# Reading the edge list in list order: lines of 512 edges, turned by TensorE, in a graph kernel

## The chip, the cores and the metric

The kernel runs on one core of a Trainium2 chip. The metric is the device time of one execution in microseconds (us): before the change 2843.96 us, the median of 3 runs (2843.47 to 2843.97). Engines are named as the profile names them: PE (TensorE), DVE (VectorE), ACT (ScalarE), POOL (GpSimd), SP (SyncE, which here only starts transfers).

## The reference, cut to what matters

A graph of 3125 nodes with 256 features and 50000 edges passes two graph blocks. The edges are sorted by `dst`; `src` and the type (0 to 6) of an edge are random.

```python
_o = jnp.argsort(dst, stable=True)
src = src[_o]; dst = dst[_o]
edge_type_7 = jax.random.randint(..., (50000,), 0, 7)

def graph_conv(x, row, col, etype, W):        # row = src, col = dst
    idx = row * N_EDGE_TYPE + etype
    s = jax.ops.segment_sum(x[col], idx, num_segments=N * N_EDGE_TYPE)
    cnt = jax.ops.segment_sum(ones, idx, num_segments=N * N_EDGE_TYPE)
    return (s / jnp.maximum(cnt, 1.0)[:, None]).reshape(N, N_EDGE_TYPE * C) @ W

# first block: h = conv1(silu(norm(x))); h = conv2(silu(norm(h))); x = layernorm(x + h + x)
# second block: two attention layers over edges grouped by dst (softmax over the edges of a dst),
# relu between them; x = layernorm(x + out)
```

## The kernel before, in words

Nodes are cut into 25 blocks of 128. A convolution is done in the other order than the reference: first a table is made, `feature_table[type * 3200 + node] = h[node] @ W[type]` (a matmul per block, 1792 columns, in four quarters), then for every edge the row of (its type, its `dst`) is fetched and added into its `src` node.

**Chunks.** For that the edges are sorted by the block of their `src`. Each block's edges (about 2048) are cut into chunks of 128, 404 used chunks in 416 places. POOL fetches the 128 rows of a chunk with one indirect transfer (a gather, L791 and L1764), DVE writes a 128x128 matrix that says which row belongs to which node, scaled (`onehot`, L537), PE multiplies it with the rows (L823, L1863), DVE adds the result into the block's part of `acc` (L561). The chunks are added strictly in order 0, 1, 2, and so on.

**Stages**, in order of time: `prepare` (places of the edges), `typed_features` (first table, and beside it the edge codes brought to their places), `first_convolution`, `second_convolution` (statistics, second table, then its gathers), `norm_and_features`, then two times an `attention_pass` with `finish_...` behind it. Between stages all engines wait for each other.

**How places are found (`prepare`, `Placement`).** The edges are loaded as 125 partitions x 400 columns, edge `p * 400 + c` in partition p, column c. `hot_blocks` marks for each of the 25 blocks which edges have their `src` in it (L177); PE counts them by column (L498); DVE runs the sum over the columns (`column_offsets`, L203); PE adds for each block how many edges of the same column stand in lower partitions (L517, L518), and DVE keeps that number where the mark is set (L483). An edge's rank inside its block therefore runs first over columns, then over partitions. `codes` (L183 to L197) packs type, `dst` and lane of an edge into one number, in two halves for the fp16 matmuls.

**How codes reach their places (`typed_features`).** 400 columns are done: 240 (`SPREAD`) by PE with one-hot matmuls (L246, L247), 160 (`SCATTERED`) by POOL with an indirect write of one column (L881). PE also counts types per node (L921). They stand between the table's matmuls (L916), 16 columns to a block. At the end SP fetches the scattered codes (L873) and DVE decodes `take`, the row that each place fetches.

**Second convolution.** DVE also lays out the list by `dst` for the attention (`Windows`: `code` L1503, `count` L1512, `lay_out`, `bring` on POOL L1585, `slide`, `decode`), while PE makes the table. SP stores the table block by block (L1743) and raises `ready` when the store of the block before has landed (L1746). 64 of the chunks have a buffer of their own (`DEEP`). The first 64 gathers of POOL's queue go in 16 rows of up to four (`ROUND`, L1770): before row j, POOL waits until `ready` has reached `need[j]`, a number that `Needs` takes from the data, the highest block of `dst` (plus one) among the edges of that row. Row j of the kernel before is the chunks j, j+17, j+34, j+51 below 64. The chunks left between (16, 33, 50) follow when all 25 blocks are stored, and then all others in order, each group of 8 when its buffers are free. PE begins chunks after its last table matmul. After chunk 319 DVE and PE pause for `Segments` (`PAUSE`, L1812), work for the attention.

## Time and profile before

| | value |
|---|---|
| median of 3 runs | 2843.96 us |
| the profiled execution, its own time | 2845.85 us |
| its span in the trace | 2844.0 us |
| PE, DVE, ACT, POOL busy | 77%, 69%, 37%, 63% of the span |
| gathers of the first convolution, POOL L791 | 416, mean 960 ns |
| gathers of the second convolution, POOL L1764 | 416, mean 960 ns |
| DMA | 319.78 MB, mean 112 GB/s |

The trace is one execution, 1.9 us above the median of the runs; 1.85 us of its own time lie outside the span. The busy shares are averages over stages with different limits, so they say little by themselves. The table of slices of the page shows the stages: POOL is at a steady 7 tenths wherever rows are gathered, and at 0 or 1 in the slices from about 880 to 1060 us, in which the second table is made.

### The profile page before, as it was taken

How to read it: one execution, taken by the hardware profiler on the slowest of the kernel's cores; microseconds unless marked ns; L12 is line 12 of the kernel's file. 1: busy time of each engine (PE TensorE's matmuls, PEld its weight loads, DVE VectorE, ACT ScalarE, POOL GpSimd, SP SyncE). 2: the span in 40 equal slices, each digit the busy share in tenths (PEclk: the TensorE clock that was granted, in tenths of full speed). 3: DMA queues.
4: the chain of work that ended last, by engine and by line, in shares of the span. 5: the costliest groups of instructions: out<-in, count | busy, mean ns of one | idle time of the engine just before them, and what ended most of it. 6: DMA issues, size and time to landing. Idle time of an engine off the chain costs nothing. (4 is left out here: it accounts for less than half of the span.)

```text
span 2844.0 us, 38268 instructions
## 1 busy us (share of the span) xinstructions
PE 2192.4 (77%) x8776; PEld 1404.6 (49%) x8776; DVE 1954.9 (69%) x6198; ACT 1053.9 (37%) x2374; POOL 1802.1 (63%) x1845
## 2 busy tenths in 40 slices
PE   7999766677677982888877668888886688888882
PEld 3555345444344541533333456666664566666661
DVE  8999678767675411855566547777678567777777
ACT  2777530000003420000000266665562656566653
POOL 1777377777772107777777277777774377777760
PEclk7999867788888995965657858888787768778885
DMA  2333233333333443333343254444441344444431
GB/s 83 93 80 92 83 94 105 105 105 105 105 105 99 158 158 106 105 105 105 105 142 106 81 150 131 139 139 131 131 131 39 124 131 139 131 138 132 138 106 45
DMA packets 160698, 319.78 MB, mean 112 GB/s; under 512 B 34558, under 2 KB 100511, under 8 KB 160543
## 3 DMA queue, kind: packets, MB, share of 16 engines
q0 software_dynamic: 85248, 222.41, 28.5%
q1 hardware_dynamic: 73526, 93.74, 9.9%
q10 hardware_dynamic: 1768, 1.83, 0.2%
q8 instruction: 65, 1.06, 0.1%
q14 instruction: 91, 0.74, 0.1%
HBM read 261.24 MB, written 56.44 MB: 112 GB/s over the span
## 5 line engine op out<-in xcount | busy, mean ns | idle before, releaser
L1925 POOL DMA_INDIRECT p_rows<-node_table,by_dst_take x832 | 789.5, 949 | 342.4 <-issue 245.6
L2140 PE MATMUL p_bank<-p_rows,p_hots 128*128 128x272 f32 x1664 | 608.3, 509 | 68.8 <-DVE p_rows L1965 67.2
L1764 POOL DMA_INDIRECT a_rows<-feature_table,by_src_take x416 | 399.3, 960 | 227.3 <-issue 123.1
L1956 DVE TENSOR_TENSOR acc<-acc,p_bank 128x272 f32 x832 | 357.9, 430 | 254.2 <-PE p_bank L2140 120.8
L561 DVE TENSOR_TENSOR acc<-acc,a_bank 128x256 f32 x832 | 348.2, 419 | 255.9 <-PE a_bank L1863 191.5
L791 POOL DMA_INDIRECT a_rows<-feature_table,by_src_take x416 | 399.6, 960 | 163.0 <-issue 119.4
L1863 PE MATMUL a_bank<-a_rows,a_hots 128*128 128x256 f32 x832 | 378.7, 571 | 130.6 <-DMA a_rows<-feature_table,by_src_take 89.5
L2140 PEld LDWEIGHTS p_bank<-p_rows,p_hots 128*128 128x128 f32 x1664 | 374.7, 245 | 186.0 <-issue 78.2
L537 DVE TENSOR_SCALAR a_hots<-col,by_src_local,weight 128x128 f32<-128x128 f32 x848 | 298.4, 353 | 104.5 <-issue 72.4
L823 PE MATMUL a_bank<-a_rows,a_hots 128*128 128x256 f32 x832 | 305.1, 492 | 78.4 <-DMA a_rows<-feature_table,by_src_take 41.8
L1863 PEld LDWEIGHTS a_bank<-a_rows,a_hots 128*128 128x128 f32 x832 | 179.6, 260 | 330.4 <-DVE a_hots L537 180.3
L1965 DVE TENSOR_TENSOR p_rows<-p_rows,p_p_weights 128x512 f32<-128x512 f32 x416 | 276.6, 674 | 0.1
L881 POOL DMA_INDIRECT sorted_codes<-code_i,dest x160 | 192.5, 1203 | 115.7 <-issue 115.7
L2150 PEld LDWEIGHTS p_p_scores<-h,p_columns 128*128 128x128 f32 x1664 | 248.5, 230 | 27.9 <-issue 18.2
L823 PEld LDWEIGHTS a_bank<-a_rows,a_hots 128*128 128x128 f32 x832 | 172.7, 238 | 169.7 <-DVE a_hots L537 92.8
L2080 ACT ACTIVATE p_hots<-col,by_dst_local 128x128 f32<-128x128 f32 x832 | 252.8, 386 | 0.0
L2150 PE MATMUL p_p_scores<-h,p_columns 128*128 x1664 | 238.9, 288 | 17.0 <-ACT p_columns L2095 17.0
L672 ACT COPY a_t_each<-a_t_out 128x224 f32 (+1 forms) x28 | 9.7, 346 | 475.5 <-PE a_t_out L666 475.5
L916 PE MATMUL f_py<-w_sb,f_ht 128*128 128x512 f32 (+1 forms) x400 | 170.0, 547 | 2.0 <-ACT f_ht L888 2.0
L1451 ACT COPY a_seg_node<-a_py 128x512 f32<-128x512 f32 (+1 forms) x7 | 3.7, 556 | 418.1 <-PE a_py L1433 418.1
L1850 PE MATMUL a_py<-a_w_sb,x_sb 128*128 128x512 f32 (+1 forms) x400 | 154.1, 546 | 3.5 <-ACT x_sb L1819 3.5
L2105 ACT ACTIVATE p_old<-p_old,seg_goes_on 1x8 f32<-1x8 f32 x52 | 15.6, 300 | 355.5 <-DVE p_old L2050 355.5
(439 smaller groups left out, 3032.2 us busy)
## 6 DMA issues: line engine op xcount, KB each, us to landing
p_lists<-local_rows SPq DMA_DIRECT2D x52, 512.0 KB
feature_table<-f_y SPq DMA_DIRECT2D x25, 896.0 KB, 4.3
feature_table<-a_y SPq DMA_DIRECT2D x25, 896.0 KB, 4.0
a_rows<-feature_table,by_src_take POOLq DMA_INDIRECT x832, 2.7
p_rows<-node_table,by_dst_take POOLq DMA_INDIRECT x832
node_table<-h SPq DMA_DIRECT2D x10, 660.0 KB
x_sb<-in_x SPq DMA_DIRECT2D x1, 3072.0 KB
sorted_codes<-code_i,dest POOLq DMA_INDIRECT x160
```

The costliest lines, as they stand in the source:

```text
L537: v.tensor_scalar(hot[:, slot, :], S.col[:, 0:P], E.local[:, bass.ds(c, 1)], weight[:, bass.ds(c, 1)], ALU.is_equal, ALU.mult).then_inc(ho ...
L561: v.tensor_tensor(part, part, banks[u % len(banks)][:, 0:width], ALU.add).then_inc(added, 1)
L791: pool.indirect_dma_start(rows[:, c % RING, :], None, table, bass.IndirectOffsetOnAxis(ap=E.take[:, c:c + 1], axis=0)).then_inc(arrived[c ...
L823: pe.matmul(banks[u % len(banks)][:, 0:CH], hot[:, u % PAIR, :], rows[:, u, :], start=True, stop=True).then_inc(done, 1)
L1764: pool.indirect_dma_start(rows[:, c % DEEP, :], None, table, bass.IndirectOffsetOnAxis(ap=E.take[:, c:c + 1], axis=0)).then_inc(landed[c % ...
L1863: pe.matmul(banks[c % len(banks)][:, 0:CH], hot[:, c % PAIR, :], rows[:, c % DEEP, :], start=True, stop=True).then_inc(done, 1)
L1925: pool.indirect_dma_start(rows[:, c % SLOTS, 0:HROW], None, node_table, bass.IndirectOffsetOnAxis(ap=E.take[:, c:c + 1], axis=0)).then_inc ...
L1956: v.tensor_tensor(part, part, banks[c % BANKS][:, 0:ACCW], ALU.add).then_inc(added, 1)
L1965: v.tensor_tensor(part, part, weight, ALU.mult).then_inc(mixed, 1)
L2080: ins = act.activation(part[:, k, :], S.col[:, 0:P], ACT.Abs, scale=-1.0, bias=E.local[:, c + k:c + k + 1])
L2140: pe.matmul(banks[c % BANKS][:, 0:ACCW], hot[:, c % SLOTS, :], rows[:, c % SLOTS, :], start=True, stop=True).then_inc(summed, 1)
L2150: ins = pe.matmul(p_scores[:, c * 2 * HEADS:(c + 1) * 2 * HEADS], columns[:, c, :], own_flat[:, bass.ds(at[c], 2 * HEADS)], start=True, st ...
```

## The change

The edge list is loaded as 98 lines of 512 edges (97 whole, one of 336), a line to a partition, by two transfers each (`load_lines`); only the end of the last two lines is padded. The block of `src`, its lane, the type and `dst` are turned by PE in four pieces of 128, so that edge `c * 128 + p` stands in partition p, column c. 391 columns hold edges (`USED`), 392 with the padding (`COLS`). Ranks, by the same rule (columns, then partitions), now follow the list. `SCATTERED` has 156 columns, `SPREAD` 235. `codes` moves behind `column_offsets`, and its last steps (`halves`) between the last rank steps. The second convolution loads `src` and `dst` again, as lines, for `Windows` (`D.load`), since the tiles of the first stage are given up. Row j of the early gathers is now the chunks 16b + j for b of 0 to 3 with j at least b; the six chunks with j below b (16, 32, 33, 48, 49, 50) come after.

```diff
-ROWS = 125
-COLS = EDGES // ROWS
+LINE = 4 * P
+LINES = -(-EDGES // LINE)
+COLS = LINES * (LINE // P)
+USED = -(-EDGES // P)
+PARTIAL = EDGES - (LINES - 1) * LINE
+PADDING = 8191
...
-SCATTERED = [c for c in range(COLS) if c % 5 in (1, 3)]
-SPREAD = [c for c in range(COLS) if c not in SCATTERED]
+SCATTERED = [c for c in range(USED - 1) if c % 5 in (1, 3)]
+SPREAD = [c for c in range(USED) if c not in SCATTERED]
...
+    v.tensor_scalar(S.ident_b[:, :], S.col[:, 0:P], S.row[:, 0:1], None, ALU.is_equal)
+    lines()
     v.tensor_scalar(S.ident[:, :], S.col[:, 0:P], S.row[:, 0:1], None, ALU.is_equal)
-    v.tensor_scalar(S.ident_b[:, :], S.col[:, 0:P], S.row[:, 0:1], None, ALU.is_equal)
     v.tensor_scalar(S.above[:, :], S.col[:, 0:P], S.row[:, 0:1], None, ALU.is_gt)
...
-    def hot_blocks(self, v, S, step, hot_made):
+    def split_lines(self, v, step, src_in, lined):
 
         T = self
-        ti, key = T.ti[:, 0:COLS], T.key_i[:, 0:COLS]
-        step(v.tensor_scalar(ti, key, 7, None, ALU.logical_shift_right))
-        step(v.tensor_copy(T.block_h[:, :], ti))
+        v.wait_ge(src_in, 32)
+        step(v.tensor_scalar(T.part_l[:, :], T.src_l[:, :], 7, None, ALU.logical_shift_right))
+        step(v.tensor_copy(T.block_b[:, :], T.part_l[:, :]))
+        v.sem_inc(lined, 1)
+        step(v.tensor_scalar(T.part_l[:, :], T.src_l[:, :], P - 1, None, ALU.bitwise_and))
+        v.tensor_copy(T.lane_b[:, :], T.part_l[:, :]).then_inc(lined, 1)
+
+    def turn_line(self, pe, S, tile, p, turned):
+
+        for k in range(LINE // P):
+            ins = pe.matmul(p[:, k * LINES:(k + 1) * LINES], tile[:, k * P:(k + 1) * P], S.ident_b[0:LINES, 0:LINES], start=True, stop=True)
+        ins.then_inc(turned, 1)
...
+    def hot_blocks(self, v, step, hot_made, turned, dst_in, type_in, lined, p_blocks):
+
+        T = self
+        v.wait_ge(turned, 1)
+        step(v.tensor_copy(by_column(T.block_h), by_line(p_blocks)))
         for b in range(BLOCKS):
+            if b == BLOCKS // 2:
+                v.wait_ge(type_in, 32)
+                v.tensor_copy(T.type_b[:, :], T.type_l[:, :]).then_inc(lined, 1)
+                v.wait_ge(dst_in, 32)
+                v.tensor_copy(T.dst_w[:, :], T.dst_l[:, :]).then_inc(lined, 1)
             v.tensor_scalar(T.hot[:, b, :], T.block_h[:, :], float(b), None, ALU.is_equal).then_inc(hot_made, 1)
 
...
+    def keep_ends(self, v, step, turned, p_types, p_dst):
+
+        T = self
+        v.wait_ge(turned, 4)
+        v.tensor_copy(by_column(T.lo), by_line(p_types))
+        step(v.tensor_copy(by_column(T.hi), by_line(p_dst)))
+
     def codes(self, v, S, step):
+
+        T = self
+        hi, lo = T.hi[:, 0:COLS], T.lo[:, 0:COLS]
+        v.scalar_tensor_tensor(S.key_bin[:, :], T.block_h[:, :], float(TYPES), lo, ALU.mult, ALU.add)
+        step(v.scalar_tensor_tensor(lo, lo, float(TCODE), hi, ALU.mult, ALU.add))
+        v.memset(T.pos[:, :], -1.0)
+        v.memset(T.odd[:, :], -1.0)
+        step(v.scalar_tensor_tensor(lo, S.key_lane[:, :], float(1 << T.pay_shift), lo, ALU.mult, ALU.add))
+
...
+    def halves(self, v, S, step, n):
 
         T = self
         ti, tj, hi, lo = T.ti[:, 0:COLS], T.tj[:, 0:COLS], T.hi[:, 0:COLS], T.lo[:, 0:COLS]
-        step(v.tensor_scalar(ti, T.key_i[:, 0:COLS], P - 1, None, ALU.bitwise_and))
-        v.tensor_copy(S.key_lane[:, :], ti)
...
+        if n == 0:
+            step(v.tensor_scalar(lo, lo, 1.0, None, ALU.add))
+        if n == 1:
+            step(v.tensor_copy(S.code_i[:, :], lo))
+        if n == 2:
+            v.tensor_scalar(tj, S.code_i[:, :], 11, None, ALU.logical_shift_right)
+        if n == 3:
+            step(v.tensor_scalar(ti, S.code_i[:, :], 2047, None, ALU.bitwise_and))
+        if n == 4:
+            v.tensor_copy(hi, tj)
+        if n == 5:
+            step(v.tensor_copy(lo, ti))
...
         v.wait_ge(totaled, 1)
         v.tensor_copy(T.n[:, :], T.n_i[:, :]).then_inc(counted, 1)
+        ends()
         v.wait_ge(first_known, 1)
...
+def by_column(tile):
+
+    return tile[:, 0:COLS].rearrange("p (r k) -> p k r", k=LINE // P)
+
+
+def by_line(p):
+
+    return p[:, 0:COLS].rearrange("p (k r) -> p k r", k=LINE // P)
+
+
+def load_lines(q, tile, edges, done):
+
+    whole = (LINES - 1) * LINE
+    q.dma_start(tile[0:LINES - 1, :], edges[0:whole].rearrange("(r e) -> r e", e=LINE)).then_inc(done, 16)
+    q.dma_start(tile[LINES - 1:LINES, 0:PARTIAL], edges[whole:].unsqueeze(0)).then_inc(done, 16)
+
+
+def pad_lines(v, tile):
+
+    return v.memset(tile[LINES - 2:LINES, PARTIAL:], PADDING)
+
...
-                v.wait_ge(src_in, 16)
-                E.hot_blocks(v, S, step, hot_made)
-                v.wait_ge(dst_in, 16)
-                v.wait_ge(type_in, 16)
+                E.hot_blocks(v, step, hot_made, lines_turned, dst_in, type_in, lined, banks[0])
+                E.keep_lanes(v, S, step, lines_turned, banks[1])
+                E.column_offsets(v, S, step, totaled, counted, first_known, started, offset_made, p_tot, p_first,
+                                 lambda: E.keep_ends(v, step, lines_turned, p_block, banks[0]))
                 E.codes(v, S, step)
-                E.column_offsets(v, S, step, totaled, counted, first_known, started, offset_made, p_tot, p_first)
...
                     if 0 <= b - LATE < len(UNITS):
                         N.take_stats(v, b - LATE)
+                    else:
+                        E.halves(v, S, step, b - LATE - len(UNITS))
...
+                pe.wait_ge(lined, 1)
+                E.turn_line(pe, S, E.block_b, banks[0], lines_turned)
+                pe.wait_ge(lined, 2)
+                E.turn_line(pe, S, E.lane_b, banks[1], lines_turned)
                 pe.wait_ge(shaped, 1)
                 for b in range(BLOCKS):
                     pe.wait_ge(hot_made, b + 1)
                     ins = pe.matmul(p_tot[0:BOTH, 0:COLS], E.unit[:, BLOCKS - 1 - b:BLOCKS - 1 - b + BOTH], E.hot[:, b, :], start=(b == 0), stop=(b == BLOCKS - 1))
                 ins.then_inc(totaled, 1)
+                pe.wait_ge(lined, 4)
+                E.turn_line(pe, S, E.type_b, p_block, lines_turned)
+                E.turn_wide(pe, S, E.dst_w, banks[0], lines_turned)
...
+    def pad(self, v):
+
+        for tile in (self.dst_l, self.src_l):
+            pad_lines(v, tile).then_inc(self.padded, 1)
+
+    def load(self, sp, src, dst):
+
+        sp.wait_ge(self.padded, 2)
+        load_lines(sp, self.dst_l, dst, self.loaded)
+        load_lines(sp, self.src_l, src, self.loaded)
+
...
     def code(self, v, S, step):
 
-        v.tensor_copy(self.dst_f[:, :], S.dst_i[:, 0:COLS])
-        step(v.tensor_copy(self.src_f[:, :], S.src_i[:, 0:COLS]))
-        v.scalar_tensor_tensor(self.code_i[:, :], self.dst_f[:, :], 4096.0, self.src_f[:, :], ALU.mult, ALU.add).then_inc(self.coded, 1)
+        v.wait_ge(self.loaded, 64)
+        v.tensor_copy(self.dst_f[0:LINES, :], self.dst_l[:, :])
+        step(v.tensor_copy(self.src_f[0:LINES, :], self.src_l[:, :]))
+        v.scalar_tensor_tensor(self.code_i[:, :], self.dst_f[0:LINES, :], 4096.0, self.src_f[0:LINES, :], ALU.mult, ALU.add).then_inc(self.coded, 1)
 
...
-            v.tensor_scalar(self.masks[b % 2][:, :], self.dst_f[:, :], float(b * P), 0.0, ALU.is_ge, ALU.add, accum_out=self.cnt[:, b:b + 1]).then_inc(self.counted, 1)
+            v.tensor_scalar(self.masks[b % 2][0:LINES, :], self.dst_f[0:LINES, :], float(b * P), 0.0, ALU.is_ge, ALU.add, accum_out=self.cnt[0:LINES, b:b + 1]).then_inc(self.counted, 1)
...
-        v.tensor_reduce(self.per_lane[:, :], self.block[:, :].rearrange("p (b j) -> p j b", j=G16 + 1)[:, 0:G16, :], AX.X, ALU.max).then_inc(self.spread, 1)
+        step(v.scalar_tensor_tensor(self.block[:, :], S.etype[:, 0:DEEP], -float(BLOCKS), self.block[:, :], ALU.mult, ALU.add))
+        for b in range(1, DEEP // G16):
+            ins = v.memset(self.block[:, b * G16:b * G16 + b], 0.0)
+        step(ins)
...
-    ROUND = [[c for c in range(j, DEEP, G16 + 1)] for j in range(G16)]
-    BETWEEN = range(G16, DEEP, G16 + 1)
+    ROUND = [[b * G16 + j for b in range(DEEP // G16) if j >= b] for j in range(G16)]
+    BETWEEN = [b * G16 + j for b in range(DEEP // G16) for j in range(b)]
...
+                D.load(sp, src, dst)
...
                 v.wait_ge(N.turned, len(UNITS))
+                D.pad(v)
                 H.per_lanes(v, S, E)
                 step = Chain(v, D.own)
                 D.code(v, S, step)
```

What stands in the queues, before and after. A name in brackets is the semaphore waited for; semaphores that were freed and taken again keep their first name in these rows, so `n0_measured` is `ready` and `n0_spread_made` is `done` here.

POOL, second convolution, before the change: the last three rows of `ROUND`, the chunks between, and the first group behind.

```order
L1764 DMA a_rows<-feature_table,by_src_take 128x256 [waits n0_measured]
L1764 DMA a_rows<-feature_table,by_src_take 128x256 x2
L1764 DMA a_rows<-feature_table,by_src_take 128x256 [waits n0_measured]
L1764 DMA a_rows<-feature_table,by_src_take 128x256 x2
L1764 DMA a_rows<-feature_table,by_src_take 128x256 [waits n0_measured]
L1764 DMA a_rows<-feature_table,by_src_take 128x256 x2
L1764 DMA a_rows<-feature_table,by_src_take 128x256 [waits n0_spread_made]
L1764 DMA a_rows<-feature_table,by_src_take 128x256 x7
```

POOL, the same place after the change, from the last two rows of `ROUND`.

```order
L1862 DMA a_rows<-feature_table,by_src_take 128x256 [waits n0_measured]
L1862 DMA a_rows<-feature_table,by_src_take 128x256 x3
L1862 DMA a_rows<-feature_table,by_src_take 128x256 [waits n0_measured]
L1862 DMA a_rows<-feature_table,by_src_take 128x256 x5
L1862 DMA a_rows<-feature_table,by_src_take 128x256 [waits n0_spread_made]
L1862 DMA a_rows<-feature_table,by_src_take 128x256 x7
```

Before, a row late in `ROUND` had three chunks and three chunks followed it under the last wait; now it has four, and six follow (one printed with the wait and five behind it). The number of gathers is the same, 416.

POOL, second convolution after the change, the first rows of `ROUND`.

```order
L1862 DMA a_rows<-feature_table,by_src_take 128x256 [waits n0_measured] x2
L1862 DMA a_rows<-feature_table,by_src_take 128x256
L1862 DMA a_rows<-feature_table,by_src_take 128x256 [waits n0_measured]
L1862 DMA a_rows<-feature_table,by_src_take 128x256 x2
L1862 DMA a_rows<-feature_table,by_src_take 128x256 [waits n0_measured]
L1862 DMA a_rows<-feature_table,by_src_take 128x256 x3
```

Row 0 has one gather, row 1 two, row 2 three: the rows grow from one to four, where before each of the first thirteen had four.

DVE, first stage, before: from the shift of `src` to the running sum over columns.

```order
L174 TENSOR_SCALAR s_ti<-src_i 128x400 [waits z_src_in]
L175 CAST z_block_h<-s_ti 128x400 [waits z_own]
L177 TENSOR_SCALAR z_hot<-z_block_h 128x400 [waits z_own]
L177 TENSOR_SCALAR z_hot<-z_block_h 128x400 x24
L183 TENSOR_SCALAR s_ti<-src_i 128x400 [waits z_type_in,z_dst_in]
L184 CAST key_lane<-s_ti 128x400 [waits z_own]
L185 CAST s_lo<-type_i 128x400
L186 CAST s_hi<-dst_i 128x400
L187 SCALAR_TENSOR_TENSOR key_bin<-z_block_h,s_lo 128x400 [waits z_own]
L188 SCALAR_TENSOR_TENSOR s_lo<-s_lo,s_hi 128x400
L189 SCALAR_TENSOR_TENSOR s_lo<-key_lane,s_lo 128x400 [waits z_own]
L190 TENSOR_SCALAR s_lo<-s_lo 128x400 [waits z_own]
```

DVE, the same place after the change (`z_rank` and `z_p_block` are the PSUM banks that hold turned lines).

```order
L203 CAST z_block_h<-z_rank 128x4x98 [waits z_lines_turned]
L210 TENSOR_SCALAR z_hot<-z_block_h 128x392 [waits z_own]
L210 TENSOR_SCALAR z_hot<-z_block_h 128x392 x11
L207 CAST z_type_b<-z_type_l 98x512 [waits z_type_in]
L209 CAST z_dst_w<-z_dst_l 98x512 [waits z_dst_in]
L210 TENSOR_SCALAR z_hot<-z_block_h 128x392 x13
L215 COPY key_lane<-z_rank 128x4x98 [waits z_lines_turned]
L255 SCALAR_TENSOR_TENSOR z_incl<-z_p_tot,zeros 57x392 [waits z_totaled,z_own]
L256 TENSOR_SCALAR z_n<-z_incl 57x1 [waits z_own]
L257 CAST z_n_i<-z_n 57x1 [waits z_own]
L258 TENSOR_SCALAR z_n_i<-z_n_i 57x1 [waits z_own]
L259 CAST z_n<-z_n_i 57x1 [waits z_own]
```

The block numbers come from PSUM, two casts of whole lines stand among the 25 marks, and the codes' instructions are gone from between the marks and the running sum.

PE, first stage, before and then after: up to the first turned nodes.

```order
L498 MATMUL z_p_tot<-z_hot,z_unit 57x400 [waits z_hot_made,z_shaped]
L498 MATMUL z_p_tot<-z_hot,z_unit 57x400 [waits z_hot_made] x24
L332 MATMUL n_p_x<-ident,x_sb 128x128 [waits z_x_in0]
L332 MATMUL n_p_x<-ident,x_sb 128x128 x7
L332 MATMUL n_p_x<-ident,x_sb 128x128 [waits n0_kept,z_x_in1]
L332 MATMUL n_p_x<-ident,x_sb 128x128 x3
```

```order
L190 MATMUL z_rank<-ident_b,z_block_b 128x98 [waits z_lined]
L190 MATMUL z_rank<-ident_b,z_block_b 128x98 x3
L190 MATMUL z_rank<-ident_b,z_lane_b 128x98 [waits z_lined]
L190 MATMUL z_rank<-ident_b,z_lane_b 128x98 x3
L575 MATMUL z_p_tot<-z_hot,z_unit 57x392 [waits z_hot_made,z_shaped]
L575 MATMUL z_p_tot<-z_hot,z_unit 57x392 [waits z_hot_made] x24
L190 MATMUL z_p_block<-ident_b,z_type_b 128x98 [waits z_lined]
L190 MATMUL z_p_block<-ident_b,z_type_b 128x98 x3
L196 MATMUL z_rank<-ident,z_dst_w 128x98 x4
L407 MATMUL n_p_x<-ident,x_sb 128x128 [waits z_x_in0]
```

Sixteen small matmuls are added, eight ahead of the 25 counting ones and eight between these and the turning of the nodes.

## Rows read from the trace of the kernel before

**Rows 1.** Windows by stage: busy of PE, PEld, DVE, ACT, POOL; clock, DMA.

```profile
57.70:344.70 287.00, 271.24 (x1286) 151.33 (x1286) 264.12 (x1306) 201.93 (x591) 192.47 (x160) 0.97 0.32 83
344.70:880.50 535.80, 361.30 (x1756) 224.21 (x1756) 388.30 (x1113) 52.92 (x101) 399.56 (x416) 0.78 0.35 102
880.50:1059.20 178.70, 166.55 (x470) 86.26 (x470) 62.71 (x191) 71.13 (x127) 7.58 (x9) 0.95 0.43 143
1059.20:1588.00 528.80, 390.38 (x875) 185.94 (x875) 293.68 (x871) 3.67 (x7) 399.28 (x416) 0.65 0.39 112
1588.00:2844.00 1256.00, 963.98 (x4255) 739.70 (x4255) 899.64 (x2577) 713.99 (x1531) 801.98 (x838) 0.77 0.42 120
```

**Rows 2.** Timeline, POOL: first and last gather of the second convolution.

```profile
1059.16 0.94 POOL L1764 DMA_INDIRECT a_rows<-feature_table,by_src_take  x1 [100.91 <-SPq L1746]
...
1583.96 0.95 POOL L1764 DMA_INDIRECT a_rows<-feature_table,by_src_take  x1 [0.30 <-issue]
```

**Rows 3.** Timeline, PE and SP, around the end of the table.

```profile
1042.55 11.33 PE L1850 MATMUL a_py<-a_w_sb,x_sb 128*128 128x512 f32 x30
1062.81 1.19 PE L1863 MATMUL a_bank<-a_rows,a_hots 128*128 128x256 f32 x2 [8.93 <-DMA a_rows<-feature_table,by_src_take]
...
1042.29 12.39 SPq L1743 DMA_DIRECT2D feature_table<-a_y  x3
```

**Rows 4.** Windows inside the second convolution's gathers, columns as in rows 1.

```profile
1060.00:1137.00 77.00, 19.08 (x32) 8.02 (x32) 10.84 (x31) 0.00 (x0) 58.12 (x63) 0.50 0.41 118
1140.00:1220.00 80.00, 66.76 (x218) 38.69 (x218) 68.37 (x220) 0.00 (x0) 60.50 (x65) 0.93 0.37 105
1220.00:1450.00 230.00, 199.11 (x369) 86.83 (x368) 124.18 (x367) 0.00 (x0) 173.94 (x185) 0.58 0.37 105
1463.00:1486.00 23.00, 11.18 (x43) 6.29 (x43) 18.76 (x39) 3.67 (x7) 18.93 (x14) 0.65 0.68 217
```

**Rows 5.** Timeline, PE: before the pause, after it, the last chunk.

```profile
1459.81 2.41 PE L1863 MATMUL a_bank<-a_rows,a_hots 128*128 128x256 f32 x4 [0.19 <-DMA a_rows<-feature_table,by_src_take]
...
1486.47 11.60 PE L1863 MATMUL a_bank<-a_rows,a_hots 128*128 128x256 f32 x36
...
1586.81 0.67 PE L1863 MATMUL a_bank<-a_rows,a_hots 128*128 128x256 f32 x2 [0.62 <-DVE acc L561]
```

**Rows 6.** Timeline, DVE: two waits of the window layout.

```profile
906.52 0.28 DVE L1675 TENSOR_REDUCE a_need_top<-a_bank 16x1 f32<-16x128 f32 x1 [8.89 <-PE a_bank L1670]
...
943.03 0.18 DVE L1526 TENSOR_SCALAR a_win_start<-a_bank 128x25 f32<-128x25 f32 x1 [23.66 <-PE a_bank L1517]
```

**Rows 7.** Timeline, PE, SP, DVE: the end of the first table.

```profile
328.52 1.03 PE L916 MATMUL f_py<-w_sb,f_ht 128*128 128x256 f32 x4
329.54 0.34 PE L246 MATMUL f_p_hi<-f_chunks,f_highs 128*128 128x416 f16 x1
...
330.04 0.34 PE L246 MATMUL f_p_hi<-f_chunks,f_highs 128*128 128x416 f16 x1
...
330.39 0.56 SPq L873 DMA_DIRECT2D scattered_i<-sorted_codes  x1
...
335.00 0.38 DVE L264 CAST s_hi<-scattered_i 128x416 f32<-128x416 int32 x1 [2.52 <-DMA scattered_i<-sorted_codes]
```

**Rows 8.** Timeline, PE and DVE, of the first stage.

```profile
7.72 6.26 PE L498 MATMUL z_p_tot<-z_hot,z_unit 128*57 128x400 f16 x25 [7.72 <-DVE z_hot L177]
19.51 0.35 PE L508 MATMUL z_p_first<-z_n,z_tri 25*57 25x1 f32 x2 [3.11 <-DVE z_n L207]
...
15.11 0.37 DVE L191 CAST code_i<-s_lo 128x400 int32<-128x400 f32 x1
...
17.75 0.98 DVE L203 TENSOR_TENSOR_SCAN z_incl<-z_p_tot,zeros 57x400 f32<-57x400 f32 x1
...
24.75 0.64 DVE L477 TENSOR_SCALAR by_src_block_of<-z_p_block 128x464 f32<-128x464 f32 x1 [2.06 <-PE z_p_block L513]
...
46.58 0.60 DVE L483 COPY_PREDICATED z_odd<-z_hot,z_rank 128x400 f32<-128x400 uint16 x1 [0.29 <-PE z_rank L518]
```

## What the change is predicted to do

> **What bounds the kernel now.** I read the windows cut at the stages first [rows 1]. In both convolutions POOL's 416 gathers fill the stage: 416 times 1.25 us (0.95 us of gather and 0.30 us of issue, as in each row of POOL's timeline) is 520 us, in stages of 535.8 and 528.8 us, while PE has 361 and 390 us of work and DVE 388 and 294. The same holds behind 1588 us, where the change moves nothing. The stage of 178.7 us between them is different: PE works 166.6 us at a clock of 0.95, POOL 7.6 us. So a gather moved into it leaves a stage that POOL fills for one in which POOL waits.
>
> POOL's timeline then shows where [rows 2]. The first gather of the second convolution starts at 1059.16 us after 100.91 us idle, released by SP's count of stored blocks (L1746); the last starts at 1583.96. POOL was free from 958.3 us, and all 64 gathers that have a buffer waited for the last block of the table. The reason is the order of the ranks. Ranks run over columns first, and one column holds an edge of each of 125 partitions, so of every part of the list. A chunk of 128 ranks therefore holds `dst` of all 25 blocks. From the reference's own list `need` comes out at 25 for all 16 rows.
>
> What follows them is in four windows [rows 4]. From 1060 to 1137 us chunk 1 was the fifth gather, chunk 2 the ninth: PE added 16 chunks while POOL fetched 63, at a granted clock of 0.50, which is 1.2 GHz. From 1140 to 1220 us it worked off the backlog, 109 chunks in 80 us, 0.734 us each, at 0.93, so mostly at 2.4 GHz. From 1220 to 1450 us it followed POOL, 184.5 chunks in 230 us, 1.247 us each.
>
> **The change, part by part.** *Early gathers.* The new ranks follow the list, which is sorted by `dst`, so chunk j of a block holds about the (j+1)th sixteenth of the nodes. From the reference's list `need` becomes 2, 4, 5, 7, 8, 10, 11, 13, 15, 16, 18, 19, 21, 22, 24, 25. The rows have 1, 2, 3 and then 4 gathers, 58 in all. The table grows by a block every 6.0 us (30 matmuls in 11.33 us, 16 to a block [rows 3]); a row of four takes 5.0 us and comes every 1.5 blocks, 9.1 us, so POOL keeps up even though it starts at 958.3 with about eight blocks stored. The count reaches 24 when SP has issued the last store, 1042.29 + 12.39 = 1054.7 us [rows 3]; row 14 then runs to 1059.7, and 25 has come by then, at 1059.16. Left are row 15 (4), the six between and 352 others, 362 gathers. The last starts 361 x 1.25 = 451.3 us later, plus the 6.0 us that the pause cost POOL before (1583.96 - 1059.16 is 524.8 us, 415 x 1.25 is 518.8). That is 1517.0 us instead of 1583.96: **67.0 us less**.
>
> Does the consumer follow? PE ends the table at 1053.9 us [rows 3], DVE's first marks are ready, and chunks 0 to 14 have landed. At 0.734 us a chunk PE is at chunk n at 1053.9 + 0.734n. Chunk n of the others lands at 1059.7 + 1.25 x 10 + 3.65 + 1.25(n - 64) = 995.9 + 1.25n (3.65 us from issue to PE, rows 2 and 3). They meet at n = 112, 1136 us; from there POOL leads as before. The buffers do not stop POOL: chunk 64 needs eight chunks done, at 1059.8, and is asked for at 1072.2. The pause came at 1462.2 and took 24.3 us [rows 5]; it comes at 1395 now, and has no load or wait that stays late. The last chunk followed the last gather by 2.9 us [rows 2, 5].
>
> A page speaks against gathers here. In the pause 14 gathers took 23 us, 1.64 us each [rows 4], beside DVE's copies of whole tiles. The Trainium skill (SBUF — State Buffer, SBUF: two separate sides) says that GpSimd cannot write the descriptors of its transfers while VectorE holds the shared port in a two-port mode; the trace agrees for the pause. By it row 14 would take 6.6 us instead of 5.0 and the gain be 65.4 us; by the window from 1140 to 1220 us, where DVE did the same marks and adds as it will here and POOL fetched 65 chunks in 80 us, 1.23 us each, it stays 67.0, and I keep that.
>
> *Added work in the second convolution.* Four small transfers, two memsets, and 25 counts 512 wide instead of 400. A cast 400 wide takes 0.37 us [rows 8], so 112 more cost 0.10 us each, 2.6 us for the counts. The loads are hidden by the 8.89 us that DVE waits for PE at 906.5, the counts by 23.66 us at 943.0 [rows 6]; without that cover both would be 6 us of later `bring`, and the early gathers have 30 us of slack. Nothing.
>
> *Fewer columns.* The first table's stage has PE busy 271 of 287 us [rows 1]. What ends it is the last store and the fetch of the scattered codes: SP issues at 330.39, DVE decodes from 335.00 [rows 7], and both wait for the last quarter's matmul at 328.52. Ahead of that five columns go in the last block, 391 to 395: five type counts and three pairs of code matmuls. A pair and two counts take 0.50 us (329.54 to 330.04 [rows 7]), so 1.4 us. Bounds: nothing, if DVE's marks set the pace there, and 9/400 of 273 us, 6.1 us, if every column counts. I take **1.4 us less**, the nearer row. POOL's scatters take 192.47 us of the stage's 287 [rows 1]; four fewer, of 128 instead of 125 rows, change nothing.
>
> *First stage.* Ahead of the marks DVE loses two 400-wide operations (0.8 us) and gains four 512-wide (0.37 x 512/400, 0.47 us each, 1.9 us), one read of PSUM (0.6 us; 0.64 us for 464, rows 8) and a wait for the lines, whose landing no row gives: 0 to 3 us, I take 1. PE's 25 counting matmuls so start 2.7 us later than 7.72 and end near 16.5 instead of 13.98 [rows 8]. The codes no longer stand ahead of the sum, which started at 17.75 and can now start at 16.6. But PE then has eight small matmuls (1 us) and its first 16 node turns to do (2.4 us: before, they lay between 13.98 and 19.51 - 3.11 = 16.40), and reaches `p_first` at about 20.0 instead of 19.51. That is 0.5 us later. The five operations of `codes` (2.4 us) lie in DVE's wait of 2.06 us before 24.75: 0.35 us. Six late rank steps get one more operation of 0.37 us where DVE waited 0.29 us of each 0.89: 0.6 us. Columns of 392 give back 0.4 us. Sum: **1.0 us more**, from -1.5 (lines at once, turns hidden) to +4.5 (every added operation counts).
>
> *Sum.* -67.0 - 1.4 + 1.0 = -67.4 us on the profiled execution's 2845.85 us, 2778.5 us. The median of the runs is 1.9 us below that execution: **2776.6 us**. About 0.2%, 5.7 us, is what a measurement of this kernel can tell from no change.
>
> **Rivals.** *PE becomes the bound.* At 1.2 GHz a chunk takes it 1.19 us, two matmuls [rows 3]. If the clock stays at 0.50 through the backlog, PE ends chunk 319 at 1053.9 + 320 x 1.19 = 1434.7, pauses 24.3 us, and needs 114.2 us for the rest: 1573.2 instead of 1587.5, 14.3 us less, 2829 us with the small terms. For it: 0.58 in the long window, 0.50 ahead of it. Against it: with a backlog the clock was 0.93 [rows 4], and PE comes from the table's stage at 0.95 [rows 1]. A mixture would lie between. The Trainium skill (TensorE: Matmul & The Clock Gate, Part 1: The HAM clock gate) has sustained activity release the throttle; the trace agrees, and the backlog is such activity.
>
> *The gathers do not start early*, because the ranks or `need` do not come out as I read them: then only the small terms are left, 2843.6 us. For it: the kernel before had the same rows and counts and got nothing of them. Against it: the rule is a sum over columns plus lower partitions, and with edge 128c + p in column c that is the list.
>
> *Slower: the fetches collide.* The rows that a gather fetches now lie in seven narrow strips of the table, one for each type, instead of all over it. If that made the memory serve them worse, transfers and not POOL would set the pace of both convolutions. It starts to cost more than the gain of 68 us plus 5.7 when the 416 + 362 gathers take 1.345 us each instead of 1.25. The engines of the DMA are 0.37 busy at 1.25 us [rows 4], so a gather's transfer would have to take 2.9 times as long. At 1.40 us it would be 2893 us. For it: nothing in this trace, since all its gathers are spread; against it: the factor.
>
> **How the numbers follow.** Forecast 0.86, PE bound or half so 0.06, no early start 0.04, slower 0.04. The forecast's own bounds: -6.1 to 0 for the columns, -1.5 to +4.5 for the first stage, and for the gathers -67 to about -55 if late rows wait behind slower ones or the last stores land later beside them: 2770 to 2793. I give 2767 to 2797, which takes in the near end of the mixture and leaves out 0.15. Faster 0.92, same 0.04 (the case without an early start), slower 0.04.
>
> **What would show it.** After the change POOL's timeline has its first row gathers near 962 us, 54 of them before 1059, and no idle time as long as 100 us; the last gather starts near 1517. PE's chunks follow the table within 2 us, at 0.73 us each to about 1136 us, at a clock above 0.9. The first table's fetch of codes comes 1.4 us earlier relative to the first stage's end, and that end lies within 58 to 59 us. Wrong would be: `need` still 25 (POOL idle to 1059), a clock of 0.50 from 1054 us on, or gathers spaced wider than 1.25 us in the long windows of either convolution.

## The result, and the profile after

The kernel after takes 2803.32 us (median of 4 runs, 2796.61 to 2810.98), the kernel before beside it 2843.97 us (2843.47 to 2844.99). The ratio is 0.9861, with a 95% interval from 0.9841 to 0.9881: 40.7 us faster, where 67.4 were forecast, and the time is above the upper end of the range, 2797 us. The profiled execution took 2796.61 us.

The stages of the kernel after, in windows cut at the same events as [rows 1] (columns as there; the first is the first stage, then the first table, the first convolution, the second table, its gathers, and the rest):

```profile
core 0: us, PE busy (x) PEld busy (x) DVE busy (x) ACT busy (x) POOL busy (x), PEclk, DMA share, GB/s
0.00:75.40 75.40, 38.41 (x150) 16.84 (x150) 48.30 (x146) 10.10 (x17) 1.19 (x7) 0.85 0.24 78
75.40:361.10 285.70, 268.88 (x1267) 149.89 (x1267) 246.91 (x1278) 199.05 (x581) 154.75 (x156) 0.97 0.26 82
361.10:896.90 535.80, 358.24 (x1757) 220.22 (x1758) 389.44 (x1113) 52.95 (x101) 398.40 (x416) 0.80 0.35 102
896.90:1075.60 178.70, 168.84 (x470) 86.55 (x471) 66.83 (x196) 71.08 (x126) 57.25 (x58) 0.95 0.55 177
1075.60:1544.60 469.00, 388.60 (x876) 184.05 (x874) 293.45 (x871) 4.07 (x8) 352.10 (x366) 0.67 0.39 114
1544.60:2794.60 1250.00, 946.57 (x4255) 723.82 (x4255) 898.68 (x2576) 713.84 (x1531) 803.06 (x838) 0.79 0.42 121
```

The first convolution is as long as before, 535.8 us (its gathers take 526.5 us from the first to the last start, and 526.9 before). POOL now works 57.25 us in the second table's stage: the early gathers are there. But the first stage is 75.4 us long where it was 57.7. Four rows of POOL's timeline in the kernel after, the first scatter, the first gather of the first convolution, and the first and the last gather of the second, give the account against [rows 2]. Behind them stand the first scatter and the first gather of the kernel before:

```profile
76.22 1.15 POOL L961 DMA_INDIRECT sorted_codes<-code_i,dest  x1 [74.39 <-POOLq L491]
361.15 0.97 POOL L871 DMA_INDIRECT a_rows<-feature_table,by_src_take  x1 [79.62 <-SPq L865]
985.18 0.94 POOL L1862 DMA_INDIRECT a_rows<-feature_table,by_src_take  x1 [5.03 <-issue]
1539.74 0.95 POOL L1862 DMA_INDIRECT a_rows<-feature_table,by_src_take  x1 [0.30 <-issue]
```

```profile
58.54 1.46 POOL L881 DMA_INDIRECT sorted_codes<-code_i,dest  x1 [56.71 <-issue]
344.71 0.98 POOL L791 DMA_INDIRECT a_rows<-feature_table,by_src_take  x1 [34.74 <-SPq L785]
```

The first scatter stood at 58.54 us before: 17.7 us later. The first gather of the first convolution moved from 344.71 to 361.15, 16.4 us later, so the fewer columns gave back 1.3. The last gather of the second moved from 1583.96 to 1539.74, so from first gather to last there are 1178.6 us instead of 1239.3: 60.7 us less. Behind it 1254.9 us are left instead of 1260.0. Nothing was changed there; 4.9 us lie between two gathers of a later layer (82.8 us apart instead of 87.6), where POOL stands idle for the norm and the node features, and the granted clock of that stretch was 0.83 against 0.79. In `lines_96`, the kernel after with its line loads cut (below), the same stretch takes 87.6 us at 0.79, so this is no gain of the change. +17.7 - 1.3 - 60.7 - 5.1 is the 49.4 us that the two spans differ by.

**Where the first stage waits.** SP, ACT and DVE in the kernel after (L347 loads the 97 whole lines, L348 the partial one; the second number is how long the instruction held its engine):

```profile
1.84 4.87 ACTq L348 DMA_DIRECT2D z_dst_l<-in_dst  x1
4.10 14.68 SPq L348 DMA_DIRECT2D z_type_l<-in_edge_type  x1
18.12 0.43 DVE L181 TENSOR_SCALAR z_part_l<-z_src_l 98x512 int32<-98x512 int32 x1 [15.24 <-DMA z_src_l<-in_src]
18.83 9.07 SPq L488 DMA_DIRECT2D x_sb<-in_x  x3
31.48 0.43 DVE L207 CAST z_type_b<-z_type_l 98x512 bf16<-98x512 int32 x1 [5.24 <-DMA z_type_l<-in_edge_type]
```

DVE stands 15.24 us for the first lines and 5.24 us for the types; before, it waited for neither. (Of these 20.5 us some 2.7 come back later in the stage: against `lines_96`, DVE ends the marks 19.1 us later and POOL's first scatter starts 16.4 us later.) SP cannot issue the node loads before 18.83 us (2.53 before). What moves meanwhile is in the view of the DMA, 40 slices of the first 60 us, busy tenths of the 16 engines and GB/s, after and then before:

```profile
DMA  0000074047009380470737978920000000000000
GB/s 0 5 22 26 25 237 141 25 130 245 25 35 311 108 296 25 119 260 25 242 133 185 313 278 197 363 83 23 24 4 0 11 0 0 0 0 0 0 0 0
```

```profile
DMA  0139999999999833100000000000000000000000
GB/s 0 19 96 251 277 296 292 341 348 351 373 345 370 278 117 107 36 8 0 0 0 11 0 0 0 0 0 0 0 0 0 0 0 0 0 0 0 0 0 5
```

Both load 5.88 MB. Before, it goes at 251 to 373 GB/s once it runs. After, there are stretches of 22 to 26 GB/s, with `src` from SP and `dst` from ACT both in flight. 25 GB/s is a busy share of 0 tenths, so about one engine of 16. At that rate `src`, issued at 1.08 us, takes 8 us if it has the engine to itself; it was in at 18.1 us, after the time of two such loads.

**Where the second convolution waits.** It loads `dst` and `src` again, alone on the queues, and DVE waits for them:

```profile
912.59 6.28 SPq L348 DMA_DIRECT2D acc<-in_src  x1
929.54 0.43 DVE L1597 CAST acc<-acc 98x512 f32<-98x512 int32 x1 [17.26 <-DMA acc<-in_src]
931.28 0.18 PE L1777 MATMUL a_bank<-ident,a_need_top 16*1 16x16 f32 x1 [3.87 <-DVE a_need_top L1772]
931.39 33.36 PE L1949 MATMUL a_py<-a_w_sb,x_sb 128*128 128x512 f32 x80
```

The 397,312 bytes take 16 us at 25 GB/s. The price is paid on PE. `a_need_top`, a step of the early gathers' `need`, stands behind these casts in DVE's order, and the small matmul that turns it (L1777) stands behind the second block of the table in PE's order. So PE, which makes the table, stands 3.87 us for DVE, which stands for the load. The next 80 matmuls of the table then take 33.36 us. In `lines_96`, where PE does not stand, they take 30.33:

```profile
911.45 30.33 PE L1950 MATMUL a_py<-a_w_sb,x_sb 128*128 128x512 f32 x80
```

The granted clock is the difference, in two windows of the kernel after and one of `lines_96` (columns as in the stages above):

```profile
931.30:935.00 3.70, 3.70 (x6) 1.60 (x7) 3.70 (x13) 0.00 (x0) 0.00 (x0) 0.50 0.85 273
935.00:940.00 5.00, 5.00 (x11) 2.23 (x10) 5.00 (x17) 1.30 (x3) 0.00 (x0) 0.75 0.62 207
911.40:915.00 3.60, 3.60 (x11) 1.66 (x11) 3.60 (x13) 0.96 (x2) 0.00 (x0) 1.00 0.62 213
```

After its 3.87 us idle PE works at 0.50, which is 1.2 GHz, and soon at 1.00 again (an estimate of the loss: half of 3.7 us and a quarter of 5.0 us, 3.1 us). From the table's first matmul to its end it takes 162.6 us, and 155.7 in `lines_96`: 3.9 us of waiting and 3.0 of slower clock. The other kernels agree: the four with 97 rows in this place (`after`, `after_again`, `no_tail`, `first_96`) stand 2.8 to 4.2 us and take 31.8 to 33.4 us for the 80 matmuls, the other six do not stand and take 30.3. The stores behind the loads on SP start late too (the first at 931.42, 34.5 us into the stage; before at 906.81, 26.3 us into it), but they catch up: in this stage the profile puts none of ACT's waits, which include those for a stored buffer, down to a store.

### The profile page after: what moved, and what is told of

It is laid out like the page before. It is cut to its first block and busy times, and to the rows that moved or that the text cites. A ratio compares the mean times of both kernels' runs of the same rounds, so it can differ in the third digit from the quotient of the medians.

```text
span 2794.6 us, 38238 instructions
## 1 busy us (share of the span) xinstructions
PE 2169.5 (78%) x8773; PEld 1381.4 (49%) x8773; DVE 1943.6 (70%) x6179; ACT 1051.1 (38%) x2364; POOL 1766.7 (63%) x1841
## 5 line engine op out<-in xcount | busy, mean ns | idle before, releaser
L2239 PE MATMUL p_bank<-p_rows,p_hots 128*128 128x272 f32 x1664 | 597.0, 501 | 73.6 <-DVE p_rows L2064 72.6
L2239 PEld LDWEIGHTS p_bank<-p_rows,p_hots 128*128 128x128 f32 x1664 | 367.4, 241 | 189.3 <-issue 80.8
L1962 PEld LDWEIGHTS a_bank<-a_rows,a_hots 128*128 128x128 f32 x832 | 177.6, 258 | 266.3 <-DVE a_hots L617 184.7
L903 PEld LDWEIGHTS a_bank<-a_rows,a_hots 128*128 128x128 f32 x832 | 168.8, 233 | 174.0 <-DVE a_hots L617 88.6
L2249 PEld LDWEIGHTS p_p_scores<-h,p_columns 128*128 128x128 f32 x1664 | 240.9, 224 | 25.7 <-issue 16.2
L2249 PE MATMUL p_p_scores<-h,p_columns 128*128 x1664 | 231.5, 283 | 15.0 <-ACT p_columns L2194 15.0
L961 POOL DMA_INDIRECT sorted_codes<-code_i,dest x156 | 154.8, 992 | 124.9 <-POOLq L491 74.4
```

The source lines that it names most:

```text
L903: pe.matmul(banks[u % len(banks)][:, 0:CH], hot[:, u % PAIR, :], rows[:, u, :], start=True, stop=True).then_inc(done, 1)
L1962: pe.matmul(banks[c % len(banks)][:, 0:CH], hot[:, c % PAIR, :], rows[:, c % DEEP, :], start=True, stop=True).then_inc(done, 1)
L2239: pe.matmul(banks[c % BANKS][:, 0:ACCW], hot[:, c % SLOTS, :], rows[:, c % SLOTS, :], start=True, stop=True).then_inc(summed, 1)
L2249: ins = pe.matmul(p_scores[:, c * 2 * HEADS:(c + 1) * 2 * HEADS], columns[:, c, :], own_flat[:, bass.ds(at[c], 2 * HEADS)], start=True, st ...
```

## Experiments

The kernel before took 2850.5 us beside `lines_96`, `lines_94`, `no_tail` and `before_113` (8 runs, 2841.4 to 2857.1), and 2844.0 beside the others (13 runs, 2837.3 to 2853.6), so ratios and profiles are compared, not times. The columns of profiles are: start of the first convolution's first gather against 344.71 us, and the time from it to the second convolution's last gather against 1239.25.

| kernel | median us | ratio (95%) | first gather | to last gather |
|---|---|---|---|---|
| after | 2803.3 | 0.9861 (0.9841 to 0.9881) | +16.4 | -60.7 |
| after_again | 2805.7 | 0.9860 (0.9832 to 0.9887) | +20.5 | -60.5 |
| lines_96 | 2782.2 | 0.9765 (0.9736 to 0.9794) | +0.4 | -67.3 |
| lines_94 | 2786.7 | 0.9774 (0.9752 to 0.9796) | +6.2 | -64.4 |
| no_tail | 2815.5 | 0.9870 (0.9847 to 0.9892) | +25.3 | -57.7 |
| before_113 | 2863.9 | 1.0055 (1.0032 to 1.0077) | +15.3 | +2.4 |
| first_96 | 2780.5 | 0.9778 (0.9753 to 0.9804) | -2.4 | -59.8 |
| even_late_gathers | 2846.4 | 1.0003 (0.9986 to 1.0019) | +0.1 | +0.9 |
| even_end | 2773.6 | 0.9759 (0.9734 to 0.9784) | -2.5 | -67.5 |

**lines_96: the 97th line by itself** (the waits count one transfer more to each load)

```diff
-    q.dma_start(tile[0:LINES - 1, :], edges[0:whole].rearrange("(r e) -> r e", e=LINE)).then_inc(done, 16)
+    q.dma_start(tile[0:96, :], edges[0:96 * LINE].rearrange("(r e) -> r e", e=LINE)).then_inc(done, 16)
+    q.dma_start(tile[96:LINES - 1, :], edges[96 * LINE:whole].rearrange("(r e) -> r e", e=LINE)).then_inc(done, 16)
```

> The kernel after, but each of its five line loads is cut in two: 96 lines in one transfer, the 97th in a second, the partial 98th as before; the same bytes to the same places, one more transfer of a single row per load. Theory S (shares): the rows of a transfer are dealt out to as many DMA engines as the largest number up to 16 that divides their count, so 97 rows, a prime, go out one behind another on a single engine (8.3 us for 97 packets of 84 ns), and 96 go out on 16. Then both late starts go: the shift of the first gather (+16.4 us against the kernel before) falls to +1 to +4 us, the end of the feature table comes some 5.7 us earlier beside that, and the time is 2803.3 - 14 - 5.7 = about 2783 us (2775 to 2790), with a spread between runs of 1 to 3 us instead of 14. Theory T (tail): the partial line, one row of 1344 bytes, holds its queue (its issuing instruction stood 14.68 us). It is still there, and a second single row stands beside it, so the time stays at 2800 to 2815 us. Theory B (big rows): rows of 2048 bytes are slow beside the node loads of the same stage; unchanged too, 2796 to 2811 us.

Its timeline, of SP, DVE and POOL, with the same events as above:

```profile
2.84 0.25 SPq L349 DMA_DIRECT2D z_type_l<-in_edge_type  x1
4.35 0.43 DVE L181 TENSOR_SCALAR z_part_l<-z_src_l 98x512 int32<-98x512 int32 x1 [1.47 <-DMA z_src_l<-in_src]
59.80 1.15 POOL L962 DMA_INDIRECT sorted_codes<-code_i,dest  x1 [57.96 <-POOLq L492]
898.86 0.43 DVE L1598 CAST acc<-acc 98x512 f32<-98x512 int32 x1 [2.66 <-DMA acc<-in_src]
962.22 0.94 POOL L1863 DMA_INDIRECT a_rows<-feature_table,by_src_take  x1 [5.04 <-issue]
1516.97 0.95 POOL L1863 DMA_INDIRECT a_rows<-feature_table,by_src_take  x1 [0.30 <-issue]
```

Both of DVE's waits fall, 15.24 to 1.47 us and 17.26 to 2.66, PE no longer stands for `a_need_top`, and the single rows, now two to a load, hold nothing. T and B are out. The first gather is 0.4 us later than before, a little less than the 1 to 4 expected. The spread of the runs stayed (2777.3 to 2791.0); the kernel before spreads as widely here, so S was wrong to expect 1 to 3 us. The spread is not the loads'.

**lines_94: the same cut at 94 and 3**

> As the kernel with 96 and 1 lines, but cut as 94 and 3. Theory S: 94 = 2 x 47 gives 2 engines, so a load takes half as long as 97 rows do, about 4.1 us instead of 8.3, with 2 packets in flight; the time lies half way, 2803 - 10 = about 2793 us (2787 to 2798). A theory in which any load of fewer than 97 rows is quick expects the time of the cut at 96; theories T and B expect 2796 to 2815 us, as for the kernel after.

The two loads in the second convolution, each kernel's DMA view (40 slices) in its own window: after (905 to 930 us, 97 rows), lines_94 (898 to 925), lines_96 (890 to 905):

```profile
DMA  0000000000000000000001000000000000000000
GB/s 0 0 0 0 0 0 0 0 0 0 0 7 10 23 16 26 26 23 26 26 26 52 26 23 26 25 23 26 26 23 26 23 26 23 26 26 23 26 5 0
```

```profile
DMA  0000000010021111111110000038999601999800
GB/s 0 0 0 0 0 0 0 0 12 6 33 67 52 49 55 49 51 52 52 52 52 36 2 0 0 0 94 256 367 358 352 229 12 35 350 344 349 281 0 0
```

```profile
DMA  0000000000000000365864000000018601000000
GB/s 0 0 0 0 0 0 0 0 0 0 0 0 0 0 0 0 131 255 175 104 235 168 0 0 0 0 0 0 0 55 240 219 22 44 0 0 0 0 0 0
```

26 GB/s with 97 rows, 52 with 94 = 2 x 47, up to 255 with 96. The Trainium skill (DMA: Bandwidth & Descriptors, Why a DMA increments its semaphore by 16 and not by 1) states theory S as a rule, on the slowest dimension of both sides, and that a transfer from SP or ACT on fewer engines takes the lowest-numbered ones; these rates bear out the first. With the second agree the 22 to 26 GB/s that `src` and `dst` have together in the first stage: they share one engine, though no view here says which.

The time was expected half way, at 2787 to 2798 us, and is 2786.7, beside a slower kernel before: nearer to `lines_96` than S said, and the medians alone (0.9774 and 0.9765) do not tell the two apart. The profiles do. DVE's first wait is half way:

```profile
11.21 0.43 DVE L181 TENSOR_SCALAR z_part_l<-z_src_l 98x512 int32<-98x512 int32 x1 [8.33 <-DMA z_src_l<-in_src]
```

But the wait for the types is gone, and the one in the second convolution, 9.55 us, ends before PE comes to `a_need_top`: PE does not stand, and the table takes 155.9 us, as in `lines_96`. What a load costs is only the part of it that is not hidden.

**no_tail: without the partial line** (its 336 edges are left out; the waits count one transfer less, and the last line is padded whole)

```diff
-    q.dma_start(tile[LINES - 1:LINES, 0:PARTIAL], edges[whole:].unsqueeze(0)).then_inc(done, 16)
```

> The kernel after without the five loads of the partial 98th line; the line is filled with the padding value, so the last 336 edges are left out (0.7% of the edges, and of the work of later stages nothing but their values changes, since the numbers of chunks and gathers are fixed in the code). Theory T: the row of 1344 bytes was what held the queues, so the time falls by the whole loss of about 20 us to 2780 to 2787 us. Theory S: the 97 rows are still on one engine; 2796 to 2811 us, and the long issuing instruction goes on to the next transfer in the queue.

DVE's two waits in it stay, and SP now stands in the node loads:

```profile
2.78 24.34 SPq L487 DMA_DIRECT2D x_sb<-in_x  x3
16.99 0.43 DVE L181 TENSOR_SCALAR z_part_l<-z_src_l 98x512 int32<-98x512 int32 x1 [13.07 <-DMA z_src_l<-in_src]
31.09 0.43 DVE L207 CAST z_type_b<-z_type_l 98x512 bf16<-98x512 int32 x1 [5.99 <-DMA z_type_l<-in_edge_type]
```

So the 14.68 us at the tail's issue were not its own: whatever stands behind the serial loads in the queue is held. The ratio is that of after. The time is 4 us above the range, beside a kernel before that was 6.5 us above its own first median. 7 us of the +25.3 were lost in the first table's stage, where the stall told of at the end stands.

**before_113: the kernel before with 113 + 12 rows** (the waits again count one transfer more)

```diff
-            q.dma_start(tile[0:ROWS, 0:COLS], edges.rearrange("(p c) -> p c", c=COLS)).then_inc(done, 16)
+            rows = edges.rearrange("(p c) -> p c", c=COLS)
+            q.dma_start(tile[0:113, 0:COLS], rows[0:113, :]).then_inc(done, 16)
+            q.dma_start(tile[113:ROWS, 0:COLS], rows[113:ROWS, :]).then_inc(done, 16)
```

> The kernel before with its own layout and order; only its three edge loads of 125 rows x 1600 bytes are cut as 113 and 12 rows. Theory S: 125 rows went out on 5 engines, 113 is a prime and goes out on 1: about 113 x 1600 bytes at the 24.4 bytes per ns of the single engine = 7.4 us a load, two of them behind one another on one queue. The marks of the first stage start some 2 to 4 us later and the codes, which need the types, wait for the last load: 5 to 12 us longer, about 2852 us (2848 to 2857). Theories T and B (a tail row, rows of 2048 bytes) have nothing here and expect 2844 us within 1 us: this kernel has no lines, no turning and no late codes.

SP and DVE in its first stage:

```profile
4.66 13.46 SPq L414 DMA_DIRECT2D type_i<-in_edge_type  x1
16.14 0.37 DVE L174 TENSOR_SCALAR s_ti<-src_i 128x400 int32<-128x400 int32 x1 [9.54 <-DMA src_i<-in_src]
29.22 0.37 DVE L183 TENSOR_SCALAR s_ti<-src_i 128x400 int32<-128x400 int32 x1 [7.86 <-DMA type_i<-in_edge_type]
```

The loss comes without lines, turning or late codes. I expected 5 to 12 us from 7.4 us a load, and it is 15.3 at the first gather: the price of one load was right by itself, but three of them from two queues go through one engine and hold the node loads behind them. That is the same mistake as in the prediction, smaller.

**first_96: even loads in the first stage only.** The five lines of lines_96 stand in a loader of their own, which only the first stage calls.

> The kernel after with the cut at 96 lines in the first stage alone; the two line loads of the second convolution keep 97 rows in one transfer. Theory S: the two losses are separate and add up. The first gather comes within 1 us of the kernel before (16 us back), and from the start of the second convolution on the kernel is late by what the serial loads cost there: the feature table ends some 6 us later, and with it the gather pace that was set at its end. Gain against the kernel before 40 + 16 = 56 to 61 us, ratio 0.979 to 0.980, between the kernel after and the one with all cuts (ratio 0.9765). Rival: the loads of the second convolution are hidden behind the work on the weights, as the prediction put it, and the first stage alone was to blame: then this equals the kernel with all cuts, -67 us.

```profile
912.20 0.43 DVE L1605 CAST acc<-acc 98x512 f32<-98x512 int32 x1 [16.98 <-DMA acc<-in_src]
```

The wait stands, PE stands 2.81 us for `a_need_top`, and the table takes 160.9 us instead of the 155.7 of `lines_96`, 5.2 us more. From first gather to last gather this kernel has 59.8 us less than before, as after (60.7), where `lines_96` has 67.3. Of these 7.5 us the loads account for the 5.2; 1.8 lie between the first gather and the table's first matmul, and their cause is open. So the loads of the second convolution were not hidden: they cost 5.2 us here and 6.9 in the kernel after. The medians, 0.9778 and 0.9765, could not have told it; the profiles do. The first gather is 2.4 us earlier than before, where at most 1 was expected.

**even_late_gathers: what the early gathers are worth** (on top of `lines_96`)

```diff
                 need = [pool.value_load(H.top_i[0:1, j:j + 1], min_val=1, max_val=BLOCKS) for j in range(G16)]
+                pool.wait_ge(ready, BLOCKS)
```

> The kernel with all cuts at 96 lines, and one wait more: before the first row of early gathers GpSimd waits until all 25 blocks of the feature table are stored, as the kernel before did in effect. This prices the early gathers alone. Prediction: 54 of them x 1.25 us = 67 us; all of that goes, and the kernel is where the kernel before is, less 0 to 1 us (first gather of the second convolution near 1059 us in the profile; ratio 0.999 to 1.001). Rival (the gain came from elsewhere too, such as cheaper counts or later stages): the kernel stays 5 us or more faster than the kernel before, ratio 0.998 or less.

```profile
1059.45 0.94 POOL L1863 DMA_INDIRECT a_rows<-feature_table,by_src_take  x1 [100.92 <-SPq L1845]
```

All of the gain is gone (1.0003, 0.9986 to 1.0019), and [rows 2] stand again: 1059.16 with 100.91 us idle. So nothing else in the change is worth 5 us, about what this interval can tell.

**even_end: the last store as 48 + 5 rows** (on top of `lines_96`)

```diff
-                sp.dma_start(out[(BLOCKS - 1) * P:, :], x[0:LAST, BLOCKS - 1, :]).then_inc(stored, 16)
+                sp.dma_start(out[(BLOCKS - 1) * P:(BLOCKS - 1) * P + 48, :], x[0:48, BLOCKS - 1, :]).then_inc(stored, 16)
+                sp.dma_start(out[(BLOCKS - 1) * P + 48:, :], x[48:LAST, BLOCKS - 1, :]).then_inc(stored, 16)
```

> The kernel with all cuts at 96 lines, and the last store of the program, 53 rows x 1024 bytes, cut as 48 and 5 rows. 53 is a prime as well: in the trace those 53 packets leave one by one, 43 ns each = 2.3 us, after everything else. Theory S: 48 rows go out on 16 engines and 5 on 5, so the packets end within 0.3 us; less the second issue (0.3 to 0.7 us), the span behind the start of the last store falls from 6.3 us to 4.3 to 4.9 us: 1.4 to 2 us faster, which the profile shows and the times alone can hardly. A theory that puts the loss on line loads, on 2048-byte rows or on single rows expects no change here, or 0.5 us more.

The last 6.7 us of `lines_96` (from 2773 us), with the 53 rows in one transfer, and the last stores of even_end (its span is 2769.8 us):

```profile
DMA  9999999999999800001000000000000000000000
GB/s 336 293 385 348 336 349 348 336 355 336 355 324 349 306 25 6 6 0 6 0 12 24 24 24 24 24 24 24 24 24 24 24 18 0 0 0 0 0 0 0
```

```profile
2766.07 1.00 SPq L1351 DMA_DIRECT2D out<-x_sb  x1
2767.12 0.33 SPq L1352 DMA_DIRECT2D out<-x_sb  x1
```

The 53 rows leave at 24 GB/s over some 2 us, behind all else. Cut, the span ends 3.7 us after that store's issue instead of 6.3 (2773.39 to 2779.7): 2.6 us less, rather more than the 1.4 to 2 expected. Its median, 2773.6 us, is the lowest here, 70 below the kernel before in the same comparison; the ratios (0.9759 and 0.9765) do not tell it from `lines_96`.

## Why the prediction was wrong

**Early gathers, -67.0: right, in place and in size.** They come out whole where the loads are even: in `lines_96` the first starts at 962.22 us (forecast 962), 54 have started by 1059, the last one at 1516.97 (1517.0), and the stretch is 67.3 us shorter. `even_late_gathers` takes all of it away. Row 14, for which the prediction weighed 6.6 us against 5.0, takes 5.1 (1054.44 to 1059.54). In the kernel after, the same gathers start from a table that ends 6.9 us later, counted from the first convolution's first gather, and 60.7 us are left.

**PE follows: right.** In the 80 us behind the table of the kernel after, and in lines_96 from 1052 us (windows, columns as before), the clock was 0.89 and 0.90, a hair under the "above 0.9" of the prediction, so mostly at 2.4 GHz. In `lines_96` that is 227 matmuls, two to a chunk, in 84 us, 0.74 us a chunk where 0.734 were forecast:

```profile
1076.00:1156.00 80.00, 65.03 (x209) 38.59 (x209) 64.37 (x207) 0.18 (x1) 59.71 (x63) 0.89 0.43 127
```

```profile
1052.00:1136.00 84.00, 69.30 (x227) 42.02 (x226) 67.46 (x217) 0.94 (x2) 61.76 (x66) 0.90 0.43 125
```

The rival of PE at 1.2 GHz did not occur.

**Fetches do not collide: right.** The first convolution's gathers keep their pace (526.5 us against 526.9), and those of the second come in place.

**Fewer columns, -1.4: right.** From the first scatter to the first gather 284.9 us instead of 286.2, -1.3, and -0.9 to -1.9 in the four kernels with even loads.

**First stage, +1.0 with -1.5 to +4.5: this step failed.** "A wait for the lines, whose landing no row gives: 0 to 3 us, I take 1." It was 15.24 us for the first and 5.24 us for the types, and the stage came out 17.7 us longer. The rest of the step held: with even loads the wait is 1.47 us, and the first scatter of the four kernels that have them in the first stage stands at 57.25 to 60.58 us (59.80 in `lines_96`) against 58.54 before. That is -1.3 to +2.0 us around a forecast of 1.0, so the bounds are borne out and the 1.0 is not told from 0. (One term has a slip: six times 0.37 less 0.29 is 0.5 us, not 0.6; the sum stays.) The error was in the bound of 3 us, which rests on no row. The last store of the kernel before, 53 rows, a prime too, stood in its trace at 23 GB/s. By the Trainium skill (DMA: Bandwidth & Descriptors, Why a DMA increments its semaphore by 16 and not by 1) a prime row count above 16 goes out on one engine, its example being 127 partitions. The upper bound should have been the serial one: three loads x 198,656 bytes at 25 GB/s, 24 us.

**Added work in the second convolution, nothing: this step failed too.** "The loads are hidden by the 8.89 us that DVE waits for PE at 906.5" [rows 6]: DVE stood 17.26 us for them. The prediction priced the loads without cover as a later `bring`, with 30 us of slack, and had the wrong path. The step that waits in those 8.89 us is `a_need_top` itself, and PE needs it behind the table's second block. So it was the table that came later, and for it there is no slack: 6.9 us, 3.9 of PE standing and 3.0 of the clock behind it, of which 6.7 reach the last gather. With 94 rows the wait of 9.55 us costs PE nothing. The counts were hidden, as forecast.

**The sum.** 16.4 instead of -0.4 up to the first gather and 60.7 instead of 67.0 behind it are 23.1 us of the miss. The medians miss by 26.7. The profiled execution of the kernel after won back 5.1 us behind the last gather, but lies 6.7 us under the median of its runs, where that of the kernel before lies 1.9 above: 23.1 - 5.1 + 8.6 = 26.6. lines_96, with both causes away, is at 0.9765, where the forecast's ratio was 2776.6 / 2843.96 = 0.9763. Agreement that close is partly luck, as the interval of the ratio is 0.9736 to 0.9794.

## What to carry to other kernels

Where a change alters the shape of a transfer, factor its row count before anything else: 97 rows went out at 26 GB/s, 94 at 52, 96 at up to 255, and one more transfer for the odd row cost 0.3 to 0.5 us of issue. Bound a landing that no row shows by the serial rate. Then name what stands behind it: in its queue, and in the order of the engine that waits for it, down to the engine that sets the pace. Here a small matmul between the table's was the link, and it cost the wait and then a slower clock. A profile shows such a load as DMA busy at 0 tenths with steady GB/s, and as a long issuing instruction of whichever transfer comes next.

## What was not expected of the hardware

A transfer that goes out serially holds the issuing of the next ones: 14.68 us at the tail in after, 24.34 us for three node loads in no_tail, 0.25 us for the same tail in lines_96. And serial transfers of both queues together got the rate of one, 22 to 26 GB/s.

The kernel before, with runs within 1.5 us of each other at first, had runs from 2837 to 2857 us in the later comparisons. A stall that can lengthen a run is seen in no_tail, 40 slices from 280 to 325 us: for some 15 us the engines are busy up to 0.9 and move 1 to 28 GB/s, and the four stores of the table there land in 8.6 us (median) instead of 4.0. It occurred in that profile alone. Its cause stays open, and so does whether it is what spreads the runs of the kernel before.

```profile
DMA  0000039997970941373638990000000796000000
GB/s 15 1 1 1 0 130 349 12 5 4 18 2 1 10 2 1 4 10 7 8 28 295 373 350 29 0 0 0 0 0 0 258 333 220 19 0 0 0 7 0
```
